# Moving the next step's key projection in front of the last output projection in a decoder kernel

## The diff under test

PE projects the keys of step i + 1 between output projections 2 and 3 of step i - 1, ahead of the scores of step i; step i + 1 then begins with projection 1, and the two probability transposes move one place forward among the numbered projections. DVE multiplies those keys by the tables at the end of step i. POOL adds their two parts (`combine`) ahead of the softmax's normalization in place of behind it. ACT rounds the high part of the keys (`query(0)`) behind the two exponentials and also rounds their middle part (`middle(i, hf, 0)`) ahead of the first `probs_hi`. In the first step the wait for the kept context moves ahead of the scores.

```diff
@@ TensorE
+            def next_keys(i, hf, w):
+                if hf == 1:
+                    pe.wait_ge(w_lo, count(5 * (w + 1) + 7))
+                project2(i + 1, 1 - hf, 0)
...
-                projection(0)
                 if first:
+                    projection(0)
                     pe.wait_ge(ln_lo, 2 * NT - 2)
                     norm_transpose(2 * NT - 2)
                 projection(1)
+                projection(2)
                 if not first:
                     turn_probs2(i - 1, 0)
-                projection(2)
+                projection(3)
                 if not first:
                     turn_probs2(i - 1, 1)
-                projection(3)
-                if not first:
                     attend2(i - 1, 0)
                     attend2(i - 1, 1)
                 projection(4)
...
-                    for t in range(NO):
+                    for t in range(NO - 1):
                         project_out2(i - 1, t)
+                if first:
+                    pe.wait_ge(ctx_kept, 32)
+                if not last:
+                    next_keys(i, hf, w)
+                if not first:
+                    project_out2(i - 1, NO - 1)
                 scores2(i, first)
@@ ScalarE
+                if n == 0 and above_zero(SC2 * i):
+                    act.wait_ge(a.score, count(SC2 * i))
...
-                    exponentials(i - 1)
+                    exponential(i - 1, 0)
+                    exponential(i - 1, 1)
+                query(0)
                 next_piece(0)
+                middle(i, hf, 0)
+                next_piece(1)
                 if not first:
                     probs_hi(i - 1, 0)
-                next_piece(1)
-                query(0)
+                query(1)
                 if not first:
                     probs_hi(i - 1, 1)
-                middle(i, hf, 0)
-                query(1)
                 next_piece(2)
@@ GpSimd
+                combine(i, hf, 0)
                 if not first:
                     normalize2(i - 1)
-                combine(i, hf, 0)
                 remainder(i, hf, 0)
+                lowest(i, hf, 0)
                 combine(i, hf, 1)
-                lowest(i, hf, 0)
                 next_piece(0)
@@ VectorE
-                turn(0)
+                if first:
+                    turn(0)
+                turn(1)
                 if not first:
                     probs_lo(i - 1, 0)
-                turn(1)
+                turn(2)
                 if not first:
                     probs_lo(i - 1, 1)
-                turn(2)
                 lo(0)
                 turn(3)
...
                 if last:
                     normalize3(0)
+                else:
+                    cos_next, sin_next = ...
+                    multiply(a2, i + 1, 1 - hf, 0, cos_next, [sin_next[0:64], sin_next[64:128]])
                 add(3)
```

More of the change, by code:

```diff
@@ L672, in attend2, with step2 @@
                     m.then_inc(a2.ou, 1)
-            def step2(i, hf, w, first=False):
+            def next_keys(i, hf, w):
+                if hf == 1:
+                    pe.wait_ge(w_lo, count(5 * (w + 1) + 7))
+                project2(i + 1, 1 - hf, 0)
+            def step2(i, hf, w, first=False, last=False):
                 def projection(n):
@@ L710, in _ @@
             step2(0, 0, 0, first=True)
-            pe.wait_ge(ctx_kept, 32)
             pe.wait_ge(ln_lo, 2 * NT)
@@ L716, in _ @@
                 step2(Step(g, 2, 2), 0, Step(g, 1, 1))
-            step2(STEPS2 - 1, 1, G - 1)
+            step2(STEPS2 - 1, 1, G - 1, last=True)
             last = STEPS2 - 1
@@ L946, in _, with exponential @@
                     split_piece(m, 2)
[L947 to L951, removed]
+            def exponential(i, c):
+                act.wait_ge(a2.shifted, count(SC2 * i + c + 1))
+                s = s2[c][:, :, :, :]
+                nc.scalar.activation(s, s, ACT.Exp, scale=SCALE2).then_inc(a2.exp, 1)
             def probs_hi(i, c):
@@ L1041, in _ @@
             nc.scalar.activation(qw, qw_i8, ACT.Copy).then_inc(q_w, 1)
-            exponentials(last)
+            exponential(last, 0)
+            exponential(last, 1)
             probs_hi(last, 0)
@@ L1644, in step2 @@
                     normalize3(0)
+                else:
+                    cos_next, sin_next = (t[:, half(1 - hf)].rearrange("p (b t) -> p b t", t=T) for t in (cos2, sin2))
+                    multiply(a2, i + 1, 1 - hf, 0, cos_next, [sin_next[0:64], sin_next[64:128]])
                 add(3)
```

## The computation

```python
q = (query @ Wq).reshape(nb, q_len, H, D).transpose(0, 2, 1, 3)
k = (key @ Wk).reshape(nb, q_len, KVH, D).transpose(0, 2, 1, 3)
v = (value @ Wv).reshape(nb, q_len, KVH, D).transpose(0, 2, 1, 3)
q = q * cos + _rotate_half(q) * sin
k = k * cos + _rotate_half(k) * sin
...
scores = jnp.einsum('bhqd,bhkd->bhqk', q, k) / jnp.sqrt(jnp.float32(D))
scores = jnp.where(mask == 0, jnp.float32(-1000000000.0), scores)
attn = jax.nn.softmax(scores, axis=-1)
x = jnp.einsum('bhqk,bhkd->bhqd', attn, v)
x = x.transpose(0, 2, 1, 3).reshape(nb, q_len, H * D)
return x @ Wo
```

## The kernel as it stood

| | before |
|---|---|
| median time of 3 runs | 801.08 us (800.34 to 803.25) |
| profiled execution, its own time | 801.25 us |
| its span in the profile | 799.5 us |
| PE busy | 720.1 us (90%) |
| DVE busy | 582.1 us (73%) |
| POOL busy | 542.8 us (68%) |
| ACT busy | 365.5 us (46%) |
| PE busy, from 320 to 720 us | 395.3 of 400 us (adding the ten stretches of 40 us) |
| granted TensorE clock there | 1.00 in each stretch |

### Profiler output for the unedited kernel

How to read it: one execution, slowest core, us unless ns; L and a number is a source line. 1 busy time by engine, 2 the same in 40 slices (tenths; PEclk the granted TensorE clock), 3 DMA queues, 4 the chain that set the end, 5 groups by cost and what they waited for, 6 DMA issues and landing times.

```text
span 799.5 us, 14288 instructions
## 1 busy us (share of the span) xinstructions
PE 720.1 (90%) x5152; PEld 589.5 (74%) x5152; DVE 582.1 (73%) x912; ACT 365.5 (46%) x930; POOL 542.8 (68%) x497
## 2 busy tenths in 40 slices
PE   5739999997786899999999999999999999999594
PEld 5629998996675677877877878778777787787451
DVE  5665644446966668787787687787877877878987
ACT  4647756655723344353453452443443434434322
POOL 3654636577728587788687787787778768777336
PEclk9869999999998899999999999999999999999786
DMA  9201111113420402101012012011110120000002
GB/s 344 73 0 40 55 45 36 41 43 104 120 92 1 146 14 68 66 13 66 17 49 79 13 52 79 13 52 48 44 52 13 66 66 13 13 26 2 1 27 80
DMA packets 21970, 43.34 MB, mean 54 GB/s; under 512 B 2096, under 2 KB 10416, under 8 KB 19632
## 3 DMA queue, kind: packets, MB, share of 16 engines
q1 hardware_dynamic: 20496, 39.76, 14.8%
q0 software_dynamic: 1440, 3.15, 1.3%
HBM read 34.51 MB, written 6.29 MB: 51 GB/s over the span
## 4 chain that ended last, share of the span: by engine, by line
PE 62%; DVE 15%; POOL 9%; issue 7%; ACT 3%; DMA 2%; SPq 0%; POOLq 0%; DVEq 0%; ACTq 0%
PE bank L431 16%; PE bank L433 15%; PE bank L432 15%; PE bank L635 3%; PE both L668 3%; POOL wol_sb L1072 3%; PE bank L652 2%; PE both L431 2%; PE both L433 2%; PE both L432 1%; POOL q2l_sb L1072 1%; POOL rest_sb L1072 1%; PE bank L553 1%; DVE rot_sb L1442 1%; DVE stat_sb L1330 1%
## 5 line engine op out<-in xcount | busy, mean ns | idle before, releaser
L431 PE MATMUL bank<-xTh_sb,wqh_sb 128*128 128x512 f32 (+1 forms) x320 | 124.6, 389 | 0.5 <-DVE rope_s_sb L1375 0.5
L433 PE MATMUL bank<-xTh_sb,wql_sb 128*128 128x512 f32 (+1 forms) x320 | 120.3, 376 | 0.0
L432 PE MATMUL bank<-xTl_sb,wqh_sb 128*128 128x512 f32 (+1 forms) x320 | 120.1, 375 | 0.0
L431 PE MATMUL bank<-woh_sb,o2h_sb 128*128 128x512 f32 x256 | 105.0, 410 | 2.1 <-DVE o2l_sb L1452 2.1
L432 PE MATMUL bank<-wol_sb,o2h_sb 128*128 128x512 f32 x256 | 102.2, 399 | 0.0
L433 PE MATMUL bank<-woh_sb,o2l_sb 128*128 128x512 f32 x256 | 102.1, 399 | 0.0
L1458 DVE TENSOR_TENSOR x_sb<-x_sb,bank 128x512 f32<-128x512 f32 x64 | 43.9, 686 | 47.3 <-PE bank L433 46.8
L431 PEld LDWEIGHTS bank<-xTh_sb,wqh_sb 128*128 128x128 f32 x320 | 60.7, 190 | 12.8 <-DVE rope_s_sb L1375 1.0
L433 PEld LDWEIGHTS bank<-xTh_sb,wql_sb 128*128 128x128 f32 x320 | 60.7, 190 | 11.8
L432 PEld LDWEIGHTS bank<-xTl_sb,wqh_sb 128*128 128x128 f32 x320 | 60.9, 190 | 9.9
L771 ACT ACTIVATE q2h_sb<-rot_sb 128x512 bf16<-128x512 f32 x64 | 40.3, 630 | 47.8 <-DVE rot_sb L1442 30.9
(11 more groups left out here) (223 smaller groups left out, 2447.6 us busy)
## 6 DMA issues: line engine op xcount, KB each, us to landing
wq_raw_sb<-wq SPq DMA_DIRECT2D x9, 1024.0 KB, 4.9
wo_raw_sb<-wo SPq DMA_DIRECT2D x8, 1024.0 KB, 4.8
v_store<-stage_sb SPq DMA_DIRECT2D x32, 128.0 KB, 1.9
v_raw_sb<-v_store SPq DMA_DIRECT2D x16, 256.0 KB, 2.6
wk_raw_sb<-wk SPq DMA_DIRECT2D x9, 256.0 KB, 2.7
x_sb<-x SPq DMA_DIRECT2D x8, 256.0 KB, 7.2
ctx_raw_sb<-ctxT SPq DMA_DIRECT2D x2, 1024.0 KB, 12.2
wq_raw_sb<-wv SPq DMA_DIRECT2D x8, 256.0 KB, 6.6
```

Of the source, the lines that this page charges most:

```text
L431: nc.tensor.matmul(o, lhs[0], rhs[0], start=first, stop=False)
L432: nc.tensor.matmul(o, lhs[0], rhs[1], start=False, stop=False)
L433: return nc.tensor.matmul(o, lhs[1], rhs[0], start=False, stop=last)
```

## A guess before measuring

PE was taken to bound the cross-attention, busy 395.3 of 400 us. From 801.1 us, plus 14 (stalls) and 1 (late output), minus 2.8 (filled wait) and 2 (gaps), it came to about 811 us, range 801 to 818.

## On the chip

Change in run time: +1.1%.

| | before | after |
|---|---|---|
| median time | 802.14 us (4 runs, 800.34 to 803.25) | 810.94 us (4 runs, 809.65 to 812.1) |
| ratio to before | | 1.0111, 95% interval 1.0082 to 1.0141: 1.1% slower, a small change but outside the noise |
| profiled execution: time, span | 801.25, 799.5 us | 812.1, 810.3 us |
| PE, DVE, POOL, ACT busy | 720.1, 582.1, 542.8, 365.5 us | 720.5, 574.7, 542.7, 361.2 us |
| from the scores of one step to those of the next, steady part, short / long | 31.22 / 32.14 us | 31.47 / 33.35 us |

A time between scores runs from the first score matmul of one step to that of the next. In the steady part these times repeat within 0.07 us. They are of two kinds, which alternate: the "long" one ends with the scores of a step with `hf == 1`, in which ACT also rounds pieces of the next weights (`next_piece`); in the "short" one it rounds none.

What follows compares the result with a forecast made beforehand.

Steps and rivals of the forecast that it cites:

- the late attention output as "1 to 2 us" on top of the stall: Second half of the value product on PE: first output part late, costing perhaps 1 to 2 us beyond the transpose stalls.
- the stall doesn't arise ... and the kernel ends at about 797 us: Strongest opposing case: probabilities' high part late within the bank's 1 us slack; about 797 us; faster by over 0.5%: 0.12.
- The size of the stall: 1.25 us with a weight piece, 0.65 us without: PE before the second transpose: stalls some 0.65 us in eight steps and 1.25 us in seven, about 14 us.
- The slack of the bank: Before the second transpose: the bank came free at 466.8, PE wanted it at 467.77, a slack of 1 us.
- POOL's added parts of the keys fit into its idle 1.46 us.: POOL ahead of the normalization: adding the keys' parts takes 1.3 us and fits into its idle 1.46 us.
- The first step's filled wait: "-2.8 us": First step's scores on PE: one key projection, about 2.8 us, fills part of a 7.8 us wait.
- The gaps before later scores: "1 to 2 us back": PE before the scores of later steps: small gaps may give back 1 to 2 us more.
- 4.8 us of gains: Gains subtracted in the sum: 2.8 us for the first step's wait and 2 us for gaps before later scores.

## Review

### Why the prediction came out at the right time for partly the wrong reason

The time forecast was 811 us and 810.94 us was measured. The forecast held that the kernel becomes slower because the first half's probabilities are rounded late on ACT, so that PE stalls before the second transpose. That stall is there, but it isn't the only thing that the time hangs on: a second wait, for the first attention output, holds PE back equally long.

**The main cause.** The change takes one projection (2.8 us) out of the stretch between the scores and the second half of the value product, and puts it behind that point. PE can't start that half before ACT and DVE have taken the first attention output out of the tile that it writes. PE could be there 2.6 us sooner (16.88 instead of 19.49 us behind the scores, as in the kernel with the two moves named below, in which nothing holds it back), but the output is taken out only 0.65 us sooner (18.21 instead of 18.86), and the slack before was 0.6 us. Two chains keep PE back on that stretch, and whichever ends later sets the time, as the rest of the step behind it took 15.0 us in every kernel with PE's new order: the rounding of the first probabilities behind the keys' middle part, which holds the second transpose; and the rounding of the attention output behind the first queries, which in turn wait for POOL's combine. With the first probabilities rounded ahead of the keys' middle part again, which cuts the first chain alone, the kernel took 811.24 us; with the second probabilities and the attention output rounded ahead of the first queries, which cuts the second alone, 810.68 us; with both moves 800.67 us. With PE's and DVE's new orders and the old ones of ACT and POOL it took 806.34 us, still slower than the 802 us of before. So about half of the loss is there with PE's (and DVE's) new order alone, the other half comes with the new lists of ACT and POOL, and a list of ACT that follows PE's new order undoes both.

**The step that failed: the late attention output as "1 to 2 us" on top of the stall, and with it "the stall doesn't arise ... and the kernel ends at about 797 us".** The forecast treated the transposes' wait as all that stands between the changed kernel and a faster one. With that wait taken away alone, the kernel stayed at 811.24 us: PE waited 1.80 in place of 0.46 us before the second value product. With only a rounding of next weights moved behind the first probabilities on ACT, the one wait fell by 0.52 us, the other rose by 0.53, and the kernel took 810.19 us. The late attention output isn't a term to add; it is a second chain of nearly equal length beside the first. With both waits gone the kernel took 800.67 us, not 797.

**The size of the stall: 1.25 us with a weight piece, 0.65 us without.** A weight piece is a part of the next head's weights that ACT rounds; only every second step has them, the long ones. The first size was near: the step from the matmul before went from 0.24 to 1.56 us, 1.3 us. The second was 0.16 us (0.24 to 0.40) in the seven short steps, against 0.65. The rows that were used came from a long step and were carried over to short ones. But in a long step POOL has just split weights until 468.7 us, which pushes the normalization to 8.05 us behind the scores; in a short one it starts at 6.71 us (scores at 495.71, normalization at 502.42). PE wants the bank 0.7 us sooner there (11.74 for 12.43 us where it doesn't wait), which leaves the chain some 0.65 us more room:

```profile
500.81 0.69 DVE L1565 TENSOR_TENSOR s_sb<-s_sb,mx_sb 128x512 f32<-128x512 f32 x1
...
502.42 2.05 POOL L1244 TENSOR_TENSOR s_sb<-s_sb,rs_sb 128x512 f32<-128x512 f32 x2 [3.84 <-DVE rs_sb L1573]
```

The slack of the bank before the change was also read a little high: it came free at 466.77 and the second transpose started at 467.61 in the timeline, 0.84 us, where the forecast had 1 us.

**"POOL's added parts of the keys fit into its idle 1.46 us."** Nearly: the combine took 1.75 us instead of 1.3, and the first transpose comes 0.2 us later in long steps (9.14 for 8.95). A DVE subtraction with two SBUF inputs stands beside POOL's work there: it began beside POOL's weight split and ended 0.6 us after the combine's start. It took 1.60 us, as in a long step before the change (1.59 us, beside a weight split too), where it takes 0.69 us in the short step with POOL idle. The Trainium skill says in "SBUF — State Buffer", section "SBUF: two separate sides", that VectorE with two SBUF inputs and GpSimd take a shared port pair in turn; this trace agrees that each is slower beside the other.

**The first step's filled wait: "-2.8 us".** The idle time before the first scores fell only from 7.75 to 6.09 us, because the scores themselves came later: 27.95 us after the step's first key projection instead of 26.38. POOL's new order puts the keys' lowest part, which waits for ACT, ahead of the combine of the first queries, which starts 3.74 us behind ACT's first rounding of the keys instead of 1.84; with the old lists of ACT and POOL it was 26.42 us again. The next time between scores also grew, by 0.6 us. What stayed of the 2.8 us is 2.8 - 1.6 - 0.6 = 0.6.

**The gaps before later scores: "1 to 2 us back".** This came true: in long steps the distance to the scores fell from 0.49 to 0.23 us, 1.6 us in six steps.

**How the sum still came out.** The medians differ by 8.8 us, the spans of the two profiled executions by 10.8. Of these, 1.6 arose before the cross-attention, in code that the change leaves alone. The first step adds 1.57 and the next time between scores 0.6; the seven short steps add 7 x 0.26 = 1.8 and the six long ones 6 x 1.2 = 7.2; the last step, which has one projection fewer, gives 1.57 back, and the end 0.45. That is 10.8. The last step's 1.57 is the projection's 2.8 less 1.2 of stalls. So the steps grew by 1.8 + 7.2 + 1.2 = 10.2 us, and by 11.8 without the 1.6 that the gaps gave back. The forecast had 15 us of such costs (14 of stalls and 1 for the attention output), about 3 too many, and 4.8 us of gains where 0.6 + 1.6 = 2.2 came, about 2.6 too many. That the two errors nearly cancelled is luck. The forecast also counted PE as busy for 395.3 of 400 us from 320 to 720 us; the stretches add up to 397.1, so that a little less was to be won there than it seemed.

The Trainium skill advises in "Perfetto Trace Analysis", section "Optimization Strategy", to find the gaps on the engine in question and the semaphore that each waits for, and then to have that dependency complete sooner. Here the trace does show the gap (1.15 us, released by the low part of the probabilities), but completing it sooner brought nothing until the next wait on the same engine was cut too (811.24 us with the one gone, 800.67 with both).

### What to carry to other kernels

When work is moved out of a stretch of the bounding engine, everything that the stretch covered has to come sooner by the same time, not only the first wait that the trace will show: list each hand-over in the stretch with its slack (here 0.6 us at the attention output, against the 2.8 us moved, and 0.8 us at the transposes' bank, against the 2.5 us by which ACT's new list delays it). The lists of the helping engines then have to follow the new order of the bounding engine's needs. If a wait vanishes without a change of the time (as that of 1.56 us here), look for a second chain behind it, in a wait that has grown; cut one, the other and both before a cause is named, and take slack from each kind of step by itself.

### What the runs showed of the hardware

Short idle times of PE can cost more than themselves. In the changed kernel with POOL adding the keys' two parts behind the normalization again (852.18 us), PE stalled for 2.4 or 3.6 us in each step. Between 300 and 762 us, 11 of 13 such stalls were followed, within some 3 us, by a stretch in which PE was slow though busy: its matmuls started about twice as far apart, those of the projections 0.43 us instead of 0.234, and the stretch of 2.5 us that was looked at had a granted clock of 0.71; 0.43 us is near what the lower level of 1.2 GHz gives for a product that takes 0.234 us at 2.4 GHz. Each such step was 1.4 us longer than the two whose stalls were the same (3.57 and 2.42 us) and whose clock stayed at 1.00. What parts the two from the eleven stays open. In the changed kernel, with stalls of at most 1.3 us in the steady part, the granted clock stayed at 1.00 from 320 to 720 us.
